# Lookup tables on 128 partitions, small loads first, chunk loads that do not wait

## The diff under test

Each of the looked-up couples gets one table tensor, padded by zeros on the host from 1000 to 1024 rows a table and laid out as 128 partitions of 1024 floats (two tables side by side). So two loads of 512 KB stand in place of four of 250 KB from 125 partitions, and one-hots, ids and row numbers are 128 partitions too. On ScalarE's queue the row numbers go ahead of the ids. The chunk loads no longer wait for the tables. TensorE takes both couples for a one-hot block as soon as that block is there, where it took all eight blocks of one couple and then of the other. The ids of the lookups sit in another part of `pij`, and the field order is unchanged in effect.

```diff
-            for f in (0, 2):
-                sp.dma_start(tbl[f], tables[FIELD_ORDER[f]].rearrange("(p c) d -> p (c d)", p=LOOKUP_PARTS)
-                             ).then_inc(tables_loaded[f], 16)
+            sp.dma_start(tbl[:, 0], lookup_tables[0]).then_inc(tables_loaded[0], 16)
...
-            for f in range(2 * LOOKED_UP):
-                sp.wait_ge(tables_loaded[f], 16)
             for k in range(HALVES * CHUNKS):
                 if k >= FIRST_CHUNKS:
                     sp.wait_ge(t_ready, max(chunk_steps(k)[0] - CHUNK_LEAD, 1))
...
-            act.dma_start(ids_all, ids_t.unsqueeze(0).broadcast_to([LOOKUP_PARTS, 2 * LOOKED_UP, HB])
+            act.dma_start(row_of[:, :], row_numbers).then_inc(row_of_loaded, 16)
+            act.dma_start(ids_all, ids_t.unsqueeze(0).broadcast_to([P, 2 * LOOKED_UP, HB])
                           ).then_inc(lookup_ids_loaded, 16)
-            act.dma_start(row_of[:, :], row_numbers).then_inc(row_of_loaded, 16)
-            for f in (1, 3):
-                act.dma_start(tbl[f], tables[FIELD_ORDER[f]].rearrange("(p c) d -> p (c d)", p=LOOKUP_PARTS)
-                              ).then_inc(tables_loaded[f], 16)
+            act.dma_start(tbl[:, 1], lookup_tables[1]).then_inc(tables_loaded[1], 16)
...
-            def look_up(m):
+            def look_up():
                 for c in range(LOOKUP_BLOCKS):
-                    pe.wait_ge(onehot_ready, c + 1)
-                    for half in range(2):
-                        f = 2 * m + half
-                        pe.wait_ge(tables_loaded[f], 16)
-                        mm = nc.tensor.matmul(ps[half * D:(half + 1) * D, LOOKUP_BANK[m], 0:HB],
-                                              tbl[f][:, c * D:(c + 1) * D], onehot[c][:, m, half * HB:(half + 1) * HB],
-                                              start=(c == 0), stop=(c == LOOKUP_BLOCKS - 1))
-                mm.then_inc(looked_up, 1)
+                    for m in range(LOOKED_UP):
+                        pe.wait_ge(onehot_ready, c + 1)
+                        pe.wait_ge(tables_loaded[m], 16)
+                        for x in range(2):
+                            mm = nc.tensor.matmul(ps[x * D:(x + 1) * D, LOOKUP_BANK[m], 0:HB],
+                                                  tbl[:, m, x * LOOKUP_BLOCKS * D + c * D:
+                                                      x * LOOKUP_BLOCKS * D + (c + 1) * D],
+                                                  onehot[c][:, m, x * HB:(x + 1) * HB],
+                                                  start=(c == 0), stop=(c == LOOKUP_BLOCKS - 1))
+                        if c == LOOKUP_BLOCKS - 1:
+                            mm.then_inc(looked_up, 1)
...
+    def table_blocks(t):
+        return _np.concatenate([t, _np.zeros((P * LOOKUP_BLOCKS - len(t), D), t.dtype)]).reshape(P, LOOKUP_BLOCKS * D)
...
+        "lookup_tables": _np.stack([_np.concatenate([table_blocks(a[f"tbl_{f}"]) for f in fields_of(c)], axis=1)
+                                    for c in range(LOOKED_UP)]),
```

More of the change, by code:

```diff
@@ L30 @@
 ZM, H1M, H2M = D1 // P, H1 // P, H2 // P
[L33 to L37, removed]
+LOOKED_UP_FIELDS = (0, 1, 2, 5)
+FIELD_ORDER = LOOKED_UP_FIELDS + tuple(f for f in range(FIELDS) if f not in LOOKED_UP_FIELDS)
+LOOKED_UP = len(LOOKED_UP_FIELDS) // 2
+LOOKUP_BLOCKS = 8
 QUADS = COUPLES // 4
@@ L278, in slot_pairs, with build @@
     return rows
-def build(nc, ids, ids_t, row_numbers, tables, k_chunks, w_t, b_pair, w1, w1_dense, b1, w2, b2, w3, dense_t, out):
+def build(nc, ids, ids_t, row_numbers, lookup_tables, tables, k_chunks, w_t, b_pair, w1, w1_dense, b1, w2, b2, w3, dense_t, out):
     with ExitStack() as ctx:
@@ L292, in build @@
         kw = sb("kw", [P, CHUNK_SLOTS * CHUNK_COLS])
-        row_of = sb("row_of", [LOOKUP_PARTS, LOOKUP_BLOCKS])
+        row_of = sb("row_of", [P, LOOKUP_BLOCKS])
         prod = sb("prod", [P, PROD_SLOTS, 2, 2 * HB])
@@ L316, in build @@
         h2 = emb[:, 0, (ZM + H1M) * HB:].rearrange("p (m b) -> p m b", b=HB)
[L319 to L322, removed]
+        tbl = emb[:, HBT:BT, :].rearrange("p t (c x) -> p (t c) x", c=2)[:, 0:LOOKED_UP]
+        onehot = [prod[:, c, :, :] for c in range(LOOKUP_BLOCKS)]
+        ids_all = pij[:, :, :, :].rearrange("p h c b -> p (h c) b")[:, 0:2 * LOOKED_UP, :].bitcast(I32)
         ps = ctx.enter_context(nc.psum_tensor("ps", [P, 8, BATCH], F32))
@@ L340, in build @@
         lookup_ids_loaded = sem("lookup_ids_loaded")
-        tables_loaded = [sem(f"tables_loaded{f}") for f in range(2 * LOOKED_UP)]
+        tables_loaded = [sem(f"tables_loaded{c}") for c in range(LOOKED_UP)]
         onehot_ready = sem("onehot_ready")
@@ L679, in _ @@
                 if kind == "lookup":
-                    look_up(item[2])
+                    if item[2] == 0:
+                        look_up()
                 elif kind == "couple":
@@ L744 @@
         "ids_t": a["ids"][:HB, list(FIELD_ORDER[:2 * LOOKED_UP])].T,
-        "row_numbers": (_np.arange(LOOKUP_PARTS)[:, None] * LOOKUP_BLOCKS + _np.arange(LOOKUP_BLOCKS)).astype(_np.float32),
+        "row_numbers": _np.arange(P * LOOKUP_BLOCKS, dtype=_np.float32).reshape(P, LOOKUP_BLOCKS),
+        "lookup_tables": _np.stack([_np.concatenate([table_blocks(a[f"tbl_{f}"]) for f in fields_of(c)], axis=1)
+                                    for c in range(LOOKED_UP)]),
         "ids": a["ids"].reshape(BT, P, FIELDS).transpose(1, 2, 0),
```

## The program it belongs to

```python
e = jnp.stack([tbl_0[ids[:, 0]], ..., tbl_31[ids[:, 31]]], axis=1)      # 512 x 32 x 64
p, q = e[:, rows, :], e[:, cols, :]                                     # rows, cols: 496 pairs
pij = jnp.einsum('bpe,dpe,bpd->bp', p, kernel, q)                       # kernel: 64 x 496 x 64
z = pij @ W.T + b                                                       # 512 x 256
h = jnp.concatenate([z, dense_ctx], axis=1)
h = jnp.maximum(h @ W_top1 + b_top1, 0.0)
h = jnp.maximum(h @ W_top2 + b_top2, 0.0)
y = h @ W_top3                                                          # 512 x 1
```

## Where the time went without the edit

| | |
|---|---|
| Time, three runs | 242.49, 244.04, 244.32 us (median 244.04) |
| Profiled execution, its time | 242.65 us |
| Its span in the trace | 240.7 us |
| Busy: TensorE, VectorE, ScalarE, GpSimd | 223.1, 160.0, 130.5, 114.5 us |
| Granted TensorE clock, mean | 1.0 of full speed |
| Chain that ended last, by engine | PE 87%, DMA 5%, issue 3%, DVE 1%, ACT 1% |
| Its line of the table loads (`emb<-in_tbl`) | 5% |
| Its line of the lookups (PE, L596) | 4% |

### Its profile

How to read it: one execution, slowest core, us unless ns; L and a number is a source line. 1 busy time by engine, 2 the same in 40 slices (tenths; PEclk the granted TensorE clock), 3 DMA queues, 4 the chain that set the end, 5 groups by cost and what they waited for, 6 DMA issues and landing times.

```text
span 240.7 us, 4764 instructions
## 1 busy us (share of the span) xinstructions
PE 223.1 (93%) x1564; PEld 132.8 (55%) x1564; DVE 160.0 (66%) x148; ACT 130.5 (54%) x951; POOL 114.5 (48%) x126
## 2 busy tenths in 40 slices
PE   7168799999999999998999999999999999899896
PEld 7056656656455645564465485674456545554583
DVE  0350676667789778985976727355887789798020
ACT  2001100106794869894678537457796659896121
POOL 2777777777777777777777777600000000000000
PEclk9999999999999999999999999999999999999999
DMA  2635673143489725443525314320211220000000
GB/s 85 136 106 190 216 276 112 29 114 114 119 277 354 275 46 190 114 125 103 163 89 182 112 27 114 106 99 0 87 21 71 87 90 1 0 3 0 0 3 0
DMA packets 11205, 25.51 MB, mean 106 GB/s; under 512 B 3260, under 2 KB 3900, under 8 KB 11054
## 3 DMA queue, kind: packets, MB, share of 16 engines
q1 hardware_dynamic: 6822, 20.25, 24.5%
q0 software_dynamic: 3840, 3.94, 8.2%
q10 hardware_dynamic: 520, 1.03, 1.1%
HBM read 25.20 MB, written 0.00 MB: 105 GB/s over the span
## 4 chain that ended last, share of the span: by engine, by line
PE 87%; DMA 5%; issue 3%; DVE 1%; ACT 1%; ACTq 0%; DVEq 0%
PE ps L643 37%; PE ps L658 19%; PE ps L636 11%; DMA emb<-in_tbl 5%; PE ps L608 5%; PE ps L667 4%; PE ps L596 4%; PE ps L708 3%; PE ps L716 3%; DVE prod L523 1%; PE ps L724 1%; ACT et L448 1%; PE ps L705 1%; PE ps L619 0%; ACT pij L469 0%
## 5 line engine op out<-in xcount | busy, mean ns | idle before, releaser
L523 DVE TENSOR_TENSOR prod<-ps,et 128x1024 f32<-128x1024 f32 x98 | 115.6, 1218 | 46.5 <-PE ps L643 46.5
L427 POOL DMA_INDIRECT emb<-in_tbl,ids_sb x120 | 113.8, 948 | 39.8 <-issue 36.3
L461 ACT ACTIVATE row_prod<-row_prod 128x64 f32<-128x64 f32 x448 | 107.1, 243 | 0.4 <-DVE row_prod L513 0.4
L643 PE MATMUL ps<-et,kw 64*128 64x256 f32 x784 | 100.5, 388 | 4.6 <-issue 2.1
L643 PEld LDWEIGHTS ps<-et,kw 64*128 64x128 f32 x784 | 74.3, 186 | 34.3 <-issue 30.4
L461 ACT ACTIVATION_READ_ACCUMULATOR row_prod<-row_prod 128x1 f32 x448 | 84.8, 189 | 0.0
L658 PE MATMUL ps<-prod,sel 128*32 128x512 f32 x392 | 47.5, 599 | 0.0
L513 DVE TENSOR_TENSOR row_prod<-ps,emb 128x1024 f32<-128x1024 f32 x30 | 36.5, 1218 | 8.5 <-PE ps L636 8.5
L448 ACT ACTIVATE et<-ps 128x256 f32<-128x256 f32 x30 | 11.5, 382 | 51.7 <-PE ps L608 51.7
L636 PE MATMUL ps<-kw,et 64*128 64x512 f32 x120 | 32.1, 611 | 0.0
L658 PEld LDWEIGHTS ps<-prod,sel 128*32 128x32 f32 x392 | 10.1, 109 | 23.1 <-issue 16.9
(11 more groups left out here) (34 smaller groups left out, 53.9 us busy)
## 6 DMA issues: line engine op xcount, KB each, us to landing
kw<-in_k_chunks SPq DMA_DIRECT2D x32, 512.0 KB, 3.5
emb<-in_tbl,ids_sb POOLq DMA_INDIRECT x120, 2.5
w_sb<-in_w_t SPq DMA_DIRECT2D x1, 1280.0 KB
w_sb<-in_w SPq DMA_DIRECT2D x2, 512.0 KB
pij<-in_ids_t ACTq DMA_DIRECT2D x1, 500.0 KB
emb<-in_tbl SPq DMA_DIRECT2D x2, 250.0 KB
emb<-in_tbl ACTq DMA_DIRECT2D x2, 250.0 KB
w1d_raw<-in_w_dense SPq DMA_DIRECT2D x1, 256.0 KB
```

Of the source, the lines that this page charges most:

```text
L427: pool.indirect_dma_start(emb[:, bt, (2 * c + x) * D:(2 * c + x + 1) * D], None, tables[f], bass.IndirectOffsetOnAxis(ids_sb[:, f, bt:bt + ...
L461: last = nc.scalar.activation(pairs, pairs, ACT.Copy, accum_out=row_sums[:, h * HBT + STEPS[h][i][4], row:row + 1])
L523: nc.vector.tensor_tensor(prod[:, a % PROD_SLOTS, :, :].rearrange("p j (g b) -> p j g b", b=HB), t.rearrange("p j (g b) -> p j g b", b=HB) ...
L643: last = nc.tensor.matmul(t[:, jj, x * HB:(x + 1) * HB], kw[own, (own_at + x) * P:(own_at + x + 1) * P], et[own, right, cols(h)], start=Tr ...
```

## Forecast, written ahead of the run

TensorE was taken to bound the kernel from about 23 us on; of 7 us gained by earlier lookups, 2.9 us should reach the end: 244.0 - 2.9 = 241.1 us, stated as 241.2 us, range 239.3 to 243.2 us.

## Timing with the edit

Run time went down by 1.4%.

The changed kernel took 239.70 us (median of five, 239.49 to 241.61 us) against 243.16 us (242.49 to 244.32 us): a ratio of 0.986, 95% interval 0.983 to 0.989, or 3.5 us faster. The traced execution is the slowest of the five, at 241.61 us with a span of 239.6 us; the spans of the other four are 237.4 to 237.8 us.

A forecast was written before the change was run, and what follows sets the result against it.

The forecast's parts named there:

- The loads on all engines: Table loads at the start: padded, they land by about 8 or 9 us, not 14 us, even beside two chunks.
- The lookups ending near 16 us, some 7 us earlier: TensorE's table lookups: one-hots start at 6 to 7 us, lookups still take about 9 us, ending some 7 us earlier.
- Gathers paced from the arrival of ids_sb at 5.03 us, and by nothing that the change shortens: GpSimd's gathers from the third couple on: one per 1.25 us, four per couple, their start unchanged by the change.
- The slack of 2.9 us at the tenth couple: Tenth couple's last gather lands at 46.7 us, transposes at 49.65 us: TensorE can move forward only 2.9 us.
- The forecast's way to no gain: Early loads share DMA engines, ids_sb lands some 2.5 us later, gathers shift, time stays 243.6 us; within 1%: chance 0.41.

The follow-up runs named there:

- second trace: The changed kernel run once more, unaltered, to get another trace: median 239.95 us, ratio 0.986; the traced execution took 240.21 us.

## Afterwards

### Why the prediction was right, and where its steps were off

The forecast was 2.9 us of gain, from 244.0 us to 241.1 us by its sum and 241.2 us as stated; 3.5 us were measured, from 243.16 to 239.70 us. The main cause is the one forecast: tables on 128 partitions land earlier (at 10.1 and not 14.0 us), so TensorE comes to the couples 3.6 to 4.5 us earlier, and part of that lead is lost where a gather by GpSimd is late. With only the padding undone the kernel took 249.62 us, 9.7 us more than the changed kernel on the same chip: its tables landed at about 21 us, and its first transposes came at 30.96 us and not at 18.8 to 19.7 us. These 9.7 us are not the price of 125 partitions alone: in the kernel before, with the chunks held back, such tables were there at 14.0 us.

- **The loads on all engines: right.** Before, the loads to 125 partitions kept 3 tenths of the DMA engines busy. The row of the DMA engines reads 2 to 7 tenths until 14 us (the forecast read 3 to 6) because the gathers are in it too. From 6 to 14 us the queues of the loads (q1 and q10) have 16.1 + 15.3 = 31.4% of 16 engines, as from 2 to 6 us (24.5 + 6.9), and the gathers (q0) come on top (queue, kind: packets, MB, share of 16 engines):

```profile
q0 software_dynamic: 172, 0.18, 25.1%
q1 hardware_dynamic: 245, 0.48, 16.1%
q10 hardware_dynamic: 331, 0.44, 15.3%
```

  In all, 93 to 160 GB/s were moved. On 128 partitions, tables, ids and chunks together kept some 9 tenths busy and moved about 400 GB/s. The Trainium skill, page "DMA: Bandwidth & Descriptors", section "Why a DMA increments its semaphore by 16 and not by 1", says that a transfer runs on the largest number of engines, up to 16, that divides the slowest dimension of both its sides, here the partitions. An estimate by that rule: 125 partitions give 5 engines (0.31 of 16) and 128 give 16; the 31.4% in the trace agree.
- **The lookups ending near 16 us, some 7 us earlier: too early.** The last table landed at 10.1 us and not at 8 or 9 us, the one-hots began at 7.2 us and not at 6 to 7 us, and the first transposes came at 18.84 us: 4.5 us earlier (3.6 us in a second trace). So the start was mis-sized, and not the work: the last 60 records took 8.09 us from 10.19 us on (9.23 us from 9.93 us on in the second trace), where the sum had 9 us. Those 9 us, taken from the kernel before, already held a stretch at TensorE's lower clock: a matmul record took 634 ns until 17 us and 379 ns after it there, and 632 ns until about 13 us in the changed kernel.
- **Gathers paced from the arrival of ids_sb at 5.03 us, and by nothing that the change shortens: wrong.** The first gather went out at 3.01 us. It waits for ids_sb, 64 KB of ids that are the first load on SyncE's queue. Beside them ScalarE's queue began with 500 KB of broadcast ids; now it begins with 4 KB of row numbers. With only that order put back the first gather went out at 5.78 us and the kernel took 242.98 us, as long as the kernel before (ratio 0.999, 0.996 to 1.002), although its first transposes (19.68 us) were as early as in the second trace of the changed kernel (19.73 us). So the forecast gave nothing to the order of two loads, and in this kernel it is worth 3.0 us, the whole gain: the padding makes the lead, and gathers that start early let part of it be kept. That holds for the change as made. With the later chunk loads (2 to 7) held back as well, the old order cost 1.4 us and left 2.9 us of gain (240.36 us).
- **The slack of 2.9 us at the tenth couple as what TensorE can move forward, with more at the neighbouring couples: wrong couple, by one mis-sized term.** I gave every gather 2.5 us to land. With the lookups earlier, five chunk loads start at 21 us, on top of the sixth couple's gathers; those took up to 6.9 us, and TensorE waited 1.77 us there (0.98 us in a second trace). The tenth couple's last gather went out at 42.49 us, so with 2.5 us to land its slack had grown to 49.65 - 42.49 - 2.5 = 4.7 us, and no wait was seen there. With chunks 2 to 7 held back the gathers of the sixth couple landed in 2.4 to 2.9 us, the sixth couple didn't wait, and the traced span fell by 4.1 us, the whole 4.15 us that its lookups had gained; the median was 238.95 us. With the chunks held and the old order of the loads, the tenth couple waited 2.1 us, and 2.9 us of gain were left in the median: the predicted limit is real, but for gathers that start at 5.64 us.
- **A wait costs more than itself: not in the sum.** In the traced execution of 241.61 us the granted clock fell to 0.5 (1.2 of 2.4 GHz) within 1 us after the 1.77 us wait, and the way to the next couple took 1.5 us longer. With only the chunk loads waiting for the tables again it was 7 us at 0.51 behind a 2.2 us wait, 2.9 us longer. That kernel ended its lookups 1.5 us earlier than the changed one and took 241.37 us, 1.4 us more. After a wait of 0.98 us, in the second trace of the changed kernel, the clock stayed at 1.00. The Trainium skill, page "TensorE: Matmul & The Clock Gate", section "What's actually happening", tells of these two levels, the lower for an array that has been idle; the rows agree as to the levels.

The errors went opposite ways: the gathers' limit was set too tight by about 1.8 us (4.7 against 2.9 us), and the lookups' lead too large (7 against 3.6 to 4.5 us). That a gain is made by the lookups and cut by late gathers was foreseen; that the number came within 0.6 us is in part luck, since the limit that gave it did not bind. In a traced execution of 240.21 us, of 3.6 us of lead at the first transposes 1.1 us was lost by the sixth couple; in one of 241.61 us, of 4.5 us of lead 1.9 us was lost by it and 1.5 us behind it. The forecast's way to no gain, ids_sb landing 2.5 us later with all loads on the same engines, didn't come with the new order. With the old one there was no gain, by another way: the first gather was only 0.75 us later than before, and the sixth couple then waited 2.4 us, with a slow stretch behind it.

What stays open: only two executions of the changed kernel, both the slowest of their sets, and one of every other were traced, so how often the changed kernel falls into the slow stretch isn't known; and taking the lookups by blocks for both couples wasn't tried alone. The gain from holding chunks 2 to 7 back, 0.7 to 1.0 us in the medians, is not settled in size, since the intervals of the ratios overlap.

### What to carry to other kernels

When a stage is moved forward, go through each later consumer with its new time: what it waits for, when that is issued, and what other transfers the earlier stage now triggers on top of it. A landing time read in a quiet stretch doesn't hold in a burst. Look at small loads that start a long paced chain: what starts beside them on the other queues can matter as much as the big load. And count a short wait of TensorE with the stretch at the lower clock that may follow.

### What the runs showed of the hardware that was not expected

- The 64 KB of ids landed 2.0 us after issue with 4 KB ahead on the other queue. With the broadcast ids issued there at the same time it was 4.8 us (512 KB on 128 partitions), and 4.0 us in the kernel before (500 KB on 125).
- The granted clock in the trace of the kernel before reads 1.00 from 14 to 17 us, while lookup records took 634 ns there, the length that they have in the changed kernel at a granted 0.50. So in these traces a granted clock of 1.00 alone doesn't show that TensorE ran at the upper level; the length of a known matmul does. The lines of the kernel before (lengths in ns, least, middle and most; then a stretch, its length, busy us and instructions of PE, PEld, DVE, ACT and POOL, granted clock, DMA share, GB/s) and of the changed one:

```profile
L596 PE MATMUL ps<-prod,emb x14: 634/634/689, 14.0 to 16.7; 125*64 125x256 f32 x14
14.00:17.00 3.00, 2.99 (x14) 2.19 (x16) 1.61 (x3) 0.00 (x0) 2.31 (x3) 1.00 0.26 85
L588 PE MATMUL ps<-prod,emb x8: 631/632/634, 10.6 to 12.0; 128*64 128x256 f32 x8
```
- Tables on 125 partitions beside two 512 KB chunks took until 21 us, 7 us longer than in the kernel before, which had no chunks beside them. Other parts of the change differ between the two as well, so how much of it the chunks cost is not shown.
